# Two weighted-sum recurrences of a decoder layer: one ratio per token, and numerator and denominator handled by shared instructions

### Which function is being tuned?

```python
# self-attention, per channel; k, v, r are projections of token-mixed x
qt = max(pp, kt + u);  e1 = exp(pp - qt);  e2 = exp(kt + u - qt)
out = (e1 * aa + e2 * vt) / (e1 * bb + e2)
pp_new = max(pp - exp(w), kt)
f1 = exp(pp - pp_new);  f2 = exp(kt - pp_new)
aa, bb, pp = f1 * aa + f2 * vt, f1 * bb + f2, pp_new
x = x + (sigmoid(r) * layernorm(out)) @ Wo.T
# cross-attention: the same recurrence with its own w, u (decay w + o instead of pp - exp(w)),
# k = layernorm(x), v = context
x = x + y
# feed-forward
x = x + ((silu(g * gate_s) * (z @ up_w.T * up_s)) @ down_w.T) * down_s      # g = z @ gate_w.T, z = layernorm(x)
```

### What does the change do?

Self-attention. Before, the output of a token took two factors, each with a Relu and an exponential on ScalarE: one for the old sums, one for the new term. Now both sums stay relative to the old maximum: the old sums have factor 1, and the new term has the one ratio exp(-max(gap - u, -60)), whose argument VectorE makes. Numerator and denominator lie in one tile `st[2, T+2]`, and the product with v (new term and scan input together), the sum, and the product with the reciprocal each are one instruction over 2 x 512 columns. In cross-attention one exponential replaces two; the new term is scaled by exp(bonus) held between -80 and 70, the output reads the state after the token instead of that before it, and sum and refinement are shared in the same way. The order of the steps is as before. The products with v of the self-attention stand ahead of the second scan.

```diff
@@ ScalarE, self @@
-                    need(act, gap_done, b, c + 1)
-                    act.activation(sl[:, 3, :], gap[:, :], ACT.Relu, bias=neg_first[:, c:c + 1]).then_inc(relu_done, 1)
-                    need(act, arg_done, b, 2 * c + 1)
+                    need(act, arg_done, b, 3 * c + 1)
                     act.activation(sl[:, 0, :], sl[:, 0, :], ACT.Exp, scale=-1.0).then_inc(exp_done, 1)
-                    act.activation(sl[:, 2, :], gap[:, :], ACT.Relu, bias=vecs[:, FIRST, c:c + 1], scale=-1.0).then_inc(relu_done, 1)
-                    need(act, arg_done, b, 2 * c + 2)
-                    act.activation(sl[:, 1, :], sl[:, 1, :], ACT.Exp).then_inc(exp_done, 1)
-                    need(act, relu_done, b, 2 * c + 2)
-                    act.activation(sl[:, 3, :], sl[:, 3, :], ACT.Exp, scale=-1.0).then_inc(exp_done, 1)
-                    act.activation(sl[:, 2, :], sl[:, 2, :], ACT.Exp, scale=-1.0).then_inc(exp_done, 1)
+                    need(act, arg_done, b, 3 * c + 2)
+                    act.activation(fade[:, c % 2, :], fade[:, c % 2, :], ACT.Exp).then_inc(exp_done, 1)
+                    need(act, arg_done, b, 3 * c + 3)
+                    act.activation(sl[:, 1, :], sl[:, 1, :], ACT.Exp, scale=-1.0).then_inc(exp_done, 1)
                 elif s.startswith("part"):
                     c = int(s[4:])
                     table(EXP_SET)
-                    need(act, den_done, b, c + 1)
-                    act.activation(slot[:, c % 2, 1, :], slot[:, c % 2, 0, :], ACT.Ln, scale=2.0 ** -DEN_SHIFT).then_inc(log_done, 1)
+                    need(act, sum_done, b, c + 1)
+                    act.activation(slot[:, c % 2, 0, :], slot[:, c % 2, 1, :], ACT.Ln, scale=2.0 ** -DEN_SHIFT).then_inc(log_done, 1)
                     need(act, log_done, b, c + 1)
-                    act.activation(slot[:, c % 2, 1, :], slot[:, c % 2, 1, :], ACT.Exp, scale=-1.0,
+                    act.activation(slot[:, c % 2, 0, :], slot[:, c % 2, 0, :], ACT.Exp, scale=-1.0,
                                    bias=den_bias[:, :]).then_inc(rec_done, 1)
@@ ScalarE, cross @@
                     need(act, ks_done, b, c + 1)
-                    act.activation(slot[:, c % 2, 1, 1:], slot[:, c % 2, 0, 1:], ACT.Exp, bias=c_new[:, c:c + 1]).then_inc(xexp_done, 1)
-                    act.activation(slot[:, c % 2, 3, :], slot[:, c % 2, 0, :], ACT.Exp).then_inc(xexp_done, 1)
...
+                    act.activation(slot[:, c % 2, 0, :], slot[:, c % 2, 1, :], ACT.Exp, bias=lower[:, c:c + 1]).then_inc(xexp_done, 1)
@@ VectorE, both @@
-            def refine(b, c, r, num, den):
+            def refine(b, c, r):
                 sl = slot[:, c % 2]
+                both = slot[:, c % 2, 1::2, :]
                 need(dve, rec_done, b, r + 1)
-                dve.tensor_tensor(sl[:, den, :], sl[:, den, :], sl[:, 1, :], ALU.mult).then_inc(refine_done, 1)
-                dve.tensor_tensor(sl[:, num, :], sl[:, num, :], sl[:, 1, :], ALU.mult).then_inc(refine_done, 1)
-                need(dve, refine_done, b, 2 * r + 2)
-                dve.scalar_tensor_tensor(out=wkv[:, c, :], in0=sl[:, den, :], scalar=2.0, in1=sl[:, num, :],
+                dve.tensor_tensor(slot[:, c % 2, 2:4, :], both, slot[:, c % 2, 0:1, :].to_broadcast([P, 2, T]), ALU.mult).then_inc(refine_done, 1)
+                need(dve, refine_done, b, r + 1)
+                dve.scalar_tensor_tensor(out=wkv[:, c, :], in0=sl[:, 2, :], scalar=2.0, in1=sl[:, 3, :],
                                          op0=ALU.subtract, op1=ALU.mult, reverse0=True).then_inc(wkv_done, 1)
@@ VectorE, self @@
                     dve.tensor_scalar(sl[:, 0, :], gap[:, :], nw[:, c:c + 1], 0.0, ALU.add, ALU.max).then_inc(arg_done, 1)
-                    dve.tensor_scalar(sl[:, 1, :], gap[:, :], ew[:, c:c + 1], None, ALU.min).then_inc(arg_done, 1)
+                    dve.tensor_scalar(fade[:, c % 2, :], gap[:, :], ew[:, c:c + 1], None, ALU.min).then_inc(arg_done, 1)
+                    dve.tensor_scalar(sl[:, 1, :], gap[:, :], vecs[:, FIRST, c:c + 1], -NEW_CAP,
+                                      ALU.subtract, ALU.max).then_inc(arg_done, 1)
                 elif s.startswith("back"):
                     c = int(s[4:])
                     sl = slot[:, c % 2]
                     vb = bank[use("v", c) % NB]
+                    decay = fade[:, c % 2, :]
+                    need(dve, exp_done, b, 3 * c + 2)
+                    need(dve, sum_done, b, c)
+                    dve.tensor_tensor_scan(st[:, 0, 1:T + 1], decay, sl[:, 0, :], 0.0, ALU.mult, ALU.add).then_inc(scan_done, 1)
                     need_filled(dve, b, "v", c)
-                    need(dve, exp_done, b, 4 * c + 1)
-                    dve.tensor_tensor(inp[:, :], sl[:, 0, :], vb[:, :], ALU.mult).then_inc(inp_done, 1)
-                    need(dve, exp_done, b, 4 * c + 2)
-                    need(dve, den_done, b, c)
-                    dve.tensor_tensor_scan(den_st[:, 1:], sl[:, 1, :], sl[:, 0, :], 0.0, ALU.mult, ALU.add).then_inc(scan_done, 1)
-                    need(dve, num_done, b, c)
-                    need(dve, inp_done, b, c + 1)
-                    dve.tensor_tensor_scan(num_st[:, 1:], sl[:, 1, :], inp[:, :], 0.0, ALU.mult, ALU.add).then_inc(scan_done, 1)
-                    need(dve, exp_done, b, 4 * c + 3)
-                    dve.tensor_tensor(gap[:, :], sl[:, 3, :], vb[:, :], ALU.mult).then_inc(newv_done, 1)
+                    need(dve, exp_done, b, 3 * c + 3)
+                    dve.tensor_tensor(slot[:, c % 2, 2:4, :], slot[:, c % 2, 0:2, :],
+                                      vb[:, :].unsqueeze(1).to_broadcast([P, 2, T]), ALU.mult).then_inc(newv_done, 1)
+                    need(dve, newv_done, b, c + 1)
+                    dve.tensor_tensor_scan(st[:, 1, 1:T + 1], decay, sl[:, 2, :], 0.0, ALU.mult, ALU.add).then_inc(scan_done, 1)
                 elif s.startswith("part"):
                     c = int(s[4:])
-                    sl = slot[:, c % 2]
+                    both = slot[:, c % 2, 1::2, :]
                     need(dve, scan_done, b, 2 * c + 2)
-                    need(dve, exp_done, b, 4 * c + 4)
-                    dve.tensor_tensor(sl[:, 0, :], sl[:, 2, :], den_st[:, 0:T], ALU.mult).then_inc(part_done, 1)
-                    dve.tensor_tensor(sl[:, 2, :], sl[:, 2, :], num_st[:, 0:T], ALU.mult).then_inc(part_done, 1)
-                    need(dve, part_done, b, 2 * c + 1)
-                    dve.tensor_tensor(sl[:, 0, :], sl[:, 0, :], sl[:, 3, :], ALU.add).then_inc(den_done, 1)
-                    need(dve, part_done, b, 2 * c + 2)
-                    need(dve, newv_done, b, c + 1)
-                    dve.tensor_tensor(sl[:, 2, :], sl[:, 2, :], gap[:, :], ALU.add).then_inc(num_done, 1)
+                    dve.tensor_tensor(both, both, st[:, :, 0:T], ALU.add).then_inc(sum_done, 1)
                 elif s.startswith("fin"):
                     c = int(s[3:])
-                    need(dve, num_done, b, c + 1)
-                    refine(b, c, c, 2, 0)
+                    need(dve, sum_done, b, c + 1)
+                    refine(b, c, c)
@@ VectorE, cross @@
                     need_filled(dve, b, "turn3", c)
-                    dve.memset(slot[:, c % 2, 1, 0:1], 1.0).then_inc(one_done, 1)
-                    dve.scalar_tensor_tensor(out=slot[:, c % 2, 0, :], in0=ramp[:, :], scalar=neg_wp[:, c:c + 1],
+                    dve.scalar_tensor_tensor(out=slot[:, c % 2, 1, :], in0=ramp[:, :], scalar=neg_wp[:, c:c + 1],
                                              in1=bank[c][:, :], op0=ALU.mult, op1=ALU.add).then_inc(ks_done, 1)
                 elif s.startswith("xback"):
                     c = int(s[5:])
...
                         need(dve, ctx_in, b, 16)
                     v = ctxt[:, c, :]
                     decay = keep[:, c:c + 1].to_broadcast([P, T])
-                    need(dve, xexp_done, b, 2 * c + 2)
-                    dve.tensor_tensor(inp[:, :], sl[:, 3, :], v, ALU.mult).then_inc(inp_done, 1)
-                    need(dve, den_done, b, C + c)
-                    dve.tensor_tensor_scan(den_st[:, 1:], decay, sl[:, 3, :], 0.0, ALU.mult, ALU.add).then_inc(scan_done, 1)
-                    need(dve, num_done, b, C + c)
-                    need(dve, inp_done, b, C + c + 1)
-                    dve.tensor_tensor_scan(num_st[:, 1:], decay, inp[:, :], 0.0, ALU.mult, ALU.add).then_inc(scan_done, 1)
-                    need(dve, one_done, b, c + 1)
-                    dve.tensor_tensor(sl[:, 2, :], sl[:, 1, :], v, ALU.mult).then_inc(part_done, 1)
+                    need(dve, xexp_done, b, c + 1)
+                    dve.tensor_tensor(sl[:, 2, :], sl[:, 0, :], v, ALU.mult).then_inc(inp_done, 1)
+                    need(dve, sum_done, b, C + c)
+                    dve.tensor_tensor_scan(st[:, 0, 2:], decay, sl[:, 0, :], 0.0, ALU.mult, ALU.add).then_inc(scan_done, 1)
+                    need(dve, inp_done, b, c + 1)
```

(53 more changed lines are left out.)

### What does the profiler show before the change?

How to read it: one execution, slowest core, us unless ns; L and a number is a source line. 1 busy time by engine, 2 the same in 40 slices (tenths; PEclk the granted TensorE clock), 3 DMA queues, 4 the chain that set the end, 5 groups by cost and what they waited for, 6 DMA issues and landing times.

```text
span 664.8 us, 8239 instructions
## 1 busy us (share of the span) xinstructions
PE 555.3 (84%) x2658; PEld 390.3 (59%) x2658; DVE 549.1 (83%) x1048; ACT 350.0 (53%) x572; POOL 24.1 (4%) x39
## 2 busy tenths in 40 slices
PE   3987582169999997789998997697998998799996
PEld 2433331067454766778453757687454757679995
DVE  6999998958999679977999859997899869996343
ACT  4546303326675428755765617764856516864231
POOL 1000000001000000001000000001000000000000
PEclk9998596559998998798999999699998998799999
DMA  8999000011010000011001000002002000000000
GB/s 313 372 373 380 1 0 0 0 33 33 0 64 1 1 16 17 0 45 52 0 2 61 0 0 32 0 10 86 0 0 64 0 0 32 0 0 33 1 33 34
DMA packets 11887, 34.73 MB, mean 52 GB/s; under 512 B 912, under 2 KB 912, under 8 KB 11664
## 3 DMA queue, kind: packets, MB, share of 16 engines
q1 hardware_dynamic: 11856, 34.37, 14.2%
HBM read 30.18 MB, written 12.85 MB: 65 GB/s over the span
## 4 chain that ended last, share of the span: by engine, by line
issue 68%; DVE 14%; PE 12%; POOL 2%; ACT 2%; DMA 1%; POOLq 0%; DVEq 0%; SPq 0%
PE gu L464 7%; PE dacc L387 4%; POOL t_rstd L342 2%; DVE t_otile L862 2%; DVE t_stats L643 1%; PE bank L362 1%; DVE t_num_st L734 1%; DVE t_num_st L800 1%; DVE t_pmax L713 1%; DVE t_slot L669 1%; DVE t_slot L670 1%; DMA t_xres<-in_x 1%; DVE t_gap L716 0%; DVE t_slot L745 0%; DVE t_otile L888 0%
## 5 line engine op out<-in xcount | busy, mean ns | idle before, releaser
L464 PE MATMUL gu<-t_z4h,t_gate 128*128 128x256 f32 x352 | 96.9, 308 | 28.7 <-DVE t_h L844 27.0
L464 PE MATMUL gu<-t_z4l,t_up 128*128 128x256 f32 x352 | 91.9, 293 | 0.0
L464 PEld LDWEIGHTS gu<-t_z4h,t_gate 128*128 128x128 f32 x352 | 70.1, 199 | 37.0 <-DVE t_h L844 30.7
L464 PE MATMUL gu<-t_z4h,t_up 128*128 128x256 f32 x352 | 91.7, 293 | 0.0
L464 PE MATMUL gu<-t_z4l,t_gate 128*128 128x256 f32 x352 | 90.4, 290 | 0.0
L600 ACT ACTIVATE t_silu<-gu,t_fsc 128x256 f32<-128x256 f32 x88 | 41.4, 476 | 87.6 <-PE gu L464 87.3
L387 PE MATMUL dacc<-t_down,t_hh 128*128 128x512 f32 x176 | 73.8, 419 | 2.0 <-DVE t_hl L686 1.7
L486 ACT ACT_TABLE_LOAD x57 | 73.1, 1283 | 1.7 <-PEq L926 0.7
L373 PE MATMUL bank<-t_z,t_wr 128*128 128x512 f32 x128 | 62.9, 642 | 13.0 <-DVE t_gap L736 11.4
L464 PEld LDWEIGHTS gu<-t_z4l,t_gate 128*128 128x128 f32 x352 | 70.2, 200 | 3.3 <-issue 2.2
L464 PEld LDWEIGHTS gu<-t_z4l,t_up 128*128 128x128 f32 x352 | 71.8, 204 | 0.0
(11 more groups left out here) (113 smaller groups left out, 977.4 us busy)
## 6 DMA issues: line engine op xcount, KB each, us to landing
t_xres<-in_x SPq DMA_DIRECT2D x8, 512.0 KB, 3.5
t_mixv<-in_ctx_t SPq DMA_DIRECT2D x4, 1024.0 KB, 5.5
out<-t_otile SPq DMA_DIRECT2D x16, 256.0 KB, 2.0
gate_words<-in_gate_t SPq DMA_DIRECT2D x1, 2816.0 KB, 17.8
up_words<-in_up_t SPq DMA_DIRECT2D x1, 2816.0 KB, 25.1
t_gate<-gate_words SPq DMA_DIRECT2D x1, 2816.0 KB, 15.5
down_words<-in_down_t SPq DMA_DIRECT2D x1, 2816.0 KB, 22.6
t_up<-up_words SPq DMA_DIRECT2D x1, 2816.0 KB, 21.2
```

The source lines that it names most:

```text
L464: last = pe.matmul(gu[u % 2][:, side, :], as_read(w[:, k, i * P:(i + 1) * P], exact), as_read(part[:, k, hf * HALF:(hf + 1) * HALF], exact ...
```

### How fast was the old version?

| | before |
|---|---|
| median time, us | 667.77 |
| span of the profiled execution, us | 664.8 |
| TensorE busy, us (share) | 555.3 (84%) |
| VectorE busy, us (share) | 549.1 (83%) |
| ScalarE busy, us (share) | 350.0 (53%) |
| GpSimd busy, us (share) | 24.1 (4%) |
| instructions of VectorE / ScalarE | 1048 / 572 |

### What happened to the run time?

| | before | after |
|---|---|---|
| median time, us | 667.46 (4 runs) | 647.37 (4 runs, 646.09 to 647.78) |
| span of the profiled execution, us | 664.8 | 645.7 |
| VectorE busy, us | 549.1 | 524.5 |
| TensorE busy, us | 555.3 | 549.5 |
| ScalarE busy, us | 350.0 | 312.7 |

What follows compares the result with a forecast made beforehand. VectorE and TensorE were taken to limit the kernel by turns. The first sequence's 9 us plus 15 us from three later passes made 24 us less, so 644 us, range 636 to 656.

Steps and rivals of the forecast that it cites:

- VectorE drops 36 us: Both attentions: self-attention saves 21 us over 16 chunks, cross-attention 15 us over 16, so VectorE 36 us, 9 per sequence.
- 1024-column durations: VectorE's shared instructions: estimated at 1.21 us for a product of 1024 columns and about 1.28 us in cross-attention.
- The first sequence: Attention with no feed-forward beside it, VectorE busy 48.5 of 50 us: gives nearly all of its 9 us.
- saving in self-attention's stretch of the later passes mostly hides behind TensorE: Self-attention in later passes: TensorE busy 45.4 of 50 us, VectorE 41.8, so the saving there should mostly hide.
- About 5 of 9 us in each later pass: Three later passes: each gives about 5 of VectorE's 9 us, 15 us in all.
- TensorE's 27 us of waits for the feed-forward product: Later passes: TensorE waits 27 us in all for the product VectorE delivers late; part of that comes back.
- is no limit, but the waits behind it shorten: ScalarE: loses two Relu and one exponential pass per self chunk, one exponential per cross chunk; waits behind it shorten.
- The earlier release of the bank that holds v: Self-attention: the bank of v comes free before the second scan instead of after it; no size given.
- The rival: 1024-column instructions run 1.5 times as long (1.8 us), 48 us more over 80, time near 680 us; slower 0.03.

### Why was the prediction right, and where its steps missed?

The main cause of the measured outcome (667.5 to 647.4 us) is VectorE's shorter work, and it is shown by putting it back: with one unread 512-column instruction more in each of the 32 chunks, VectorE's busy time rose from 524.5 to 543.8 us and the kernel took 666.4 us, 19.0 us for 19.3. With the shared instructions split again VectorE's busy time rose by 6.3 us and the kernel's by 6.5. In these two runs the time follows VectorE one for one, although TensorE is busy for as large a share of the span. Of the 24.6 us of VectorE's time that the change saved, 20.1 reached the time; the forecast was 24 of 36. That the total came out near is in part luck: it had the saving too large and the share that reaches the end too small.

- **"VectorE drops 36 us" was mis-sized: it dropped 24.6** (13.7 in self-attention, forecast 21; 10.9 in cross-attention, forecast 15). This is the term of the sum that failed. The forecast added durations, 0.683 us for a product of 512 columns, and the summed durations did fall by 36.3 us; VectorE's time did not. In the trace the next independent one starts after 0.60 us, and only one that waits for it comes after 0.72. So a merge was worth 0.08 us (6.3 us over 80, by the run that split them) and not 0.15, and each product that the new algebra drops was worth 0.60. A self chunk became 0.74 us shorter (10.53 to 9.79), not 1.3. The forecast's 1024-column durations were exact to 0.01 us; the sum over neighbours was not. The Trainium skill, page "VectorE: DVE Perf Modes", section "The TRN2 errata", says that a large tile pays the fixed cost of an instruction once and many small ones pay it each time, and gives (N + 151)/0.96 ns for an fp32 tensor_tensor; for 1024 columns this makes 1.224 us, and the trace agrees (1.219). But its 151 cycles, an estimated 0.157 us by that formula, are not what a merge saves in this trace: it saves 0.08 us, about half, as an independent neighbour starts 0.08 us before the recorded end.
- **"The first sequence" (attention alone, no feed-forward beside it) "gives nearly all of its 9 us": right in kind.** It gave 5.8 us of the 6.1 us that VectorE really saved there.
- **That the saving in self-attention's stretch of the later passes mostly hides behind TensorE was wrong.** In the first of the three passes that stretch shrank by 3.9 us (63.55 to 59.63), with VectorE 3.6 us less, and cross-attention's by 1.7. With self-attention changed alone the kernel took 656.0 us, 11.7 us less than before. The step failed by its window: 340 to 390 us of the trace of before (TensorE busy 45.4 of 50 us, VectorE 41.8) holds 33.55 us of self-attention, in which VectorE was busy 32.05 and TensorE 28.90, and 16.45 us behind it in which TensorE never paused. Over the whole stretch TensorE was busy 58.2 of 63.55 us in the second pass, at full clock; its idle time fell from 5.35 to 1.65 us. A busy share of 92% did not mean that nothing could be gained.
- **"About 5 of 9 us in each later pass" came out at 5.1 to 5.4** of 6.0 to 6.3 us saved. Two errors cancelled: the saving was smaller, and more of it reached the end. The forecast expected TensorE's 27 us of waits for the feed-forward product to shrink; they fell to 19.4.
- **ScalarE "is no limit, but the waits behind it shorten": right in part, with one surprise.** VectorE's waits for the recurrences' exponentials fell from 11.1 to 4.7 us, but a new one for the reciprocal took 4.0 back. With ScalarE's removed passes put back behind the exponentials the kernel took 647.8 us, so the load is free here. With the same passes in their old places, ahead of and between the exponentials, it took 658.8 us, for VectorE waited 10.3 us more. A likely reason, read from the order of the steps and not tried, is that VectorE's scan now comes first, with no product ahead of it to fill the wait.
- **The earlier release of the bank that holds v** took TensorE's waits for it from 11.7 to 2.7 us. It gained nothing visible without VectorE's time, for it was still there when VectorE's time alone was put back (waits of 3.4 us) and the kernel took 666.4 us; TensorE then waited for the bank of k, 5.8 us instead of 0.9. No run takes this step back alone.
- **The rival**, shared instructions 1.5 times as long (1.8 us), did not happen: 1.22 and 1.28 us.

What was given back: the part behind the last pass, without any recurrence, took 63.1 us instead of 60.8, and over the whole span the feed-forward's matmuls were 118.6 ns apart instead of 114.8, also where the clock was full in both. With an unused tile of 16 bytes per partition, which gave the matmuls' operands `z4h` and `z4l` their old addresses, that part took 61.1 us, though at a granted clock of 1.00 against 0.98, and the distance was 116.6; the median, 645.4 us, is not clear of 647.4. The cause stays open. So does one difference: with the unread instructions added the kernel stood within 1.3 us of before, although VectorE was still busy 5.3 us less. How much of that is the slower matmuls, how much VectorE's new wait of 3.8 us for the reciprocal in cross-attention, and how much TensorE's longer wait for the rest term `t_hl` (5.7 us against 1.7) was not tried.

### What carries over to other kernels?

Price what an in-order engine saves by the distance from start to start of neighbours in the timeline, not by the mean duration: two independent instructions cost less than twice one, and a merge buys only the difference. Cut a window where its stage begins and ends before asking which engine is the limit in it: 16 us of the next stage turned the answer round here. Look for passes to drop before instructions to join; here joining gave about 6.5 of 20 us. Ask of a helper engine's passes whether they stand ahead of a result that the bound engine waits for; here only those cost.

### What was not expected of the hardware?

- Independent VectorE instructions overlap by 0.08 us (duration 0.68, start to start 0.60 us at 512 columns of fp32); dependent ones come 0.03 to 0.04 us behind the end (0.72 us from the start at 512 columns, 1.25 at 1024). The Trainium skill, page "VectorE: DVE Perf Modes", section "The DRAIN you can't avoid", says that the next instruction does not start until the pipe is empty, and adds that one that is not held starts earlier. The trace agrees with the second: independent neighbours start 0.08 us before the recorded end.
- TensorE's 256-column matmuls with loads between them were 114.8 ns apart in one program and 118.6 in another with the same instructions on TensorE, at the same granted clock, and 116.6 with the tiles up to `gap` moved back by 16 bytes per partition. Why is open.
